# Row scores in units of three pairs across head groups, and another order of the first transfers, in a fused attention and feed-forward kernel

**Profiler page.** The page is one execution under the profiler, slowest core; times in us unless marked ns, Lnnn a source line. Parts: engine busy times, 40 slices in busy tenths (PEclk is TensorE's granted clock), DMA queues, the critical chain, the costliest instruction groups (busy, mean ns, idle before and its releaser), DMA issues.

```text
span 1206.6 us, 18390 instructions
## 1 busy us (share of the span) xinstructions
PE 1164.8 (97%) x7321; PEld 803.8 (67%) x7321; DVE 784.3 (65%) x1150; ACT 499.9 (41%) x664; POOL 552.5 (46%) x497
## 2 busy tenths in 40 slices
PE   5689999999999999999999999999999999999997
PEld 3244777657785677747776577756778577775886
DVE  5957764677747777377765777467764777748513
ACT  3466412762138511565116631276213851156311
POOL 1347523564237632475225752356423763246433
PEclk8579999999999999999999999999999999999999
DMA  8961323413224312323234132342222432132000
GB/s 301 340 182 31 125 69 90 106 71 105 72 55 107 140 58 49 89 73 140 71 75 115 57 119 61 73 107 85 91 72 55 107 140 67 41 77 67 1 1 18
DMA packets 44893, 111.72 MB, mean 93 GB/s; under 512 B 8001, under 2 KB 19649, under 8 KB 44737
## 3 DMA queue, kind: packets, MB, share of 16 engines
q1 hardware_dynamic: 39808, 97.94, 28.5%
q10 hardware_dynamic: 4992, 12.54, 3.1%
HBM read 88.95 MB, written 21.50 MB: 92 GB/s over the span
## 4 chain that ended last, share of the span: by engine, by line
PE 89%; DMA 5%; POOL 2%; issue 2%; DVE 1%; ACT 1%; ACTq 0%; SPq 0%; POOLq 0%; DVEq 0%
PE PS L1172 53%; PE PS L1089 10%; PE PS L1108 6%; PE PS L1058 6%; PE PS L1001 5%; PE PS L1115 3%; DMA g_raw<-h1T_dram 2%; PE PS L1121 2%; PE PS L1018 2%; DMA g_raw<-h2T_dram 1%; POOL diag_probs L524 1%; PE PS L1137 1%; PE PS L1273 1%; DMA x_tok<-x_dram 0%; POOL rstd L537 0%
## 5 line engine op out<-in xcount | busy, mean ns | idle before, releaser
L745 DVE TENSOR_REDUCE neg_max<-PS 128x3 f32<-128x1536 f32 x168 | 257.6, 1575 | 65.3 <-PE PS L1058 65.3
L647 ACT ACTIVATE probsT<-PS 128x1024 f32<-128x1024 f32 x256 | 248.1, 1021 | 79.3 <-PE PS L1089 79.3
L511 POOL TENSOR_TENSOR hidA_lo<-hidA_full,hidA_hi 128x512 fp32r<-128x512 f32 x128 | 174.1, 1360 | 231.7 <-DVE hidA_hi L964 186.8
L1172 PE MATMUL PS<-hidA_hi,g 128*128 128x512 f32 x512 | 205.6, 402 | 0.4 <-POOL hidA_lo L511 0.4
L1172 PE MATMUL PS<-hidC_hi,g 128*128 128x512 f32 x512 | 203.9, 398 | 0.0
L1172 PE MATMUL PS<-hidA_lo,g 128*128 128x512 f32 x512 | 200.0, 391 | 0.0
L1172 PE MATMUL PS<-hidC_lo,g 128*128 128x512 f32 x512 | 199.8, 390 | 0.0
L524 POOL TENSOR_TENSOR diag_probs<-probsT,mask 128x512 f32<-128x512 f32 x120 | 157.0, 1313 | 60.8 <-PE PS L1172 31.1
L511 POOL TENSOR_TENSOR hidC_lo<-hidC_full,hidC_hi 128x512 fp32r<-128x512 f32 x64 | 82.4, 1287 | 198.5 <-DVE hidC_hi L964 198.5
L1089 PE MATMUL PS<-stacks 66*128 66x512 f32 x512 | 153.8, 423 | 4.2 <-ACT probsT L647 4.2
L668 ACT ACTIVATE hidC_full<-PS,scales 128x512 f32<-128x512 f32 x64 | 44.2, 690 | 240.0 <-PE PS L1172 240.0
(11 more groups left out here) (122 smaller groups left out, 1595.0 us busy)
## 6 DMA issues: line engine op xcount, KB each, us to landing
stacks<-qk_rows SPq DMA_DIRECT2D x124, 256.0 KB
stacks<-qk_rows SPq DMA_DIRECT2D x246, 128.0 KB
qk_rows<-qk_hi SPq DMA_DIRECT2D x16, 512.0 KB, 2.6
qk_rows<-qk_lo SPq DMA_DIRECT2D x16, 512.0 KB, 3.0
xT_sb<-xT_dram SPq DMA_DIRECT2D x8, 512.0 KB, 4.1
g_raw<-h1T_dram ACTq DMA_DIRECT2D x4, 1024.0 KB, 15.4
g_raw<-h2T_dram ACTq DMA_DIRECT2D x4, 1024.0 KB, 13.6
x_tok<-x_dram SPq DMA_DIRECT2D x8, 512.0 KB, 5.1
```

What stands on the lines that cost most here:

```text
L511: nc.gpsimd.tensor_tensor(lo[:, m, :], full[:, m, :], hi[:, m, :], ALU.subtract).then_inc(lo_done, 1)
L647: nc.scalar.activation(PT[:, s % RING, 2 * pair:2 * pair + 2, :], PS[:, 2 * pair:2 * pair + 2, :], ACT.Exp, scale=SCALE).then_inc(exp_done, 1)
L745: nc.vector.tensor_reduce(NEGM[:, group // 2, at + lo:at + hi], PS[:, 3 * side:3 * side + hi - lo, :], AX.X, ALU.max, negate=True).then_in ...
L1172: ins = nc.tensor.matmul(out, d if swapped else w, w if swapped else d, start=(k == 0 and part == 0), stop=(k == kts - 1 and part == 1))
```

**Timings so far.**

| | us |
|---|---|
| median of 3 runs | 1209.21 (1206.0 to 1213.03) |
| the profiled execution | 1208.37 |
| its span | 1206.6 |
| TensorE busy in the span | 1164.8 (97%) |
| VectorE busy | 784.3 (65%) |
| ScalarE busy | 499.9 (41%) |
| GpSimd busy | 552.5 (46%) |
| TensorE idle ahead of the first row scores, ended by the stack's transfer | 7.5 |
| TensorE idle in row scores for maxima of the start | 10.5 in 9 waits |
| TensorE idle ahead of transposed scores, ended by ScalarE | 4.2 in 1 wait |

**Computes.**

```python
q, k, v = (x @ W.T + b for each of q, k, v)      # 16 heads of 16 features
p = softmax(q @ k.T / sqrt(512)) * triu(ones)    # mask behind the softmax
x = layernorm(x + layernorm(x + p @ v) * gamma + beta)
h = silu((x @ w1.T) * s1) * ((x @ w2.T) * s2)    # hidden size 1024
h = gelu((h @ h1.T) * s1h)                       # layer 2
h = gelu((h @ h2.T) * s2h)                       # layer 3
x = layernorm(x + (h @ w3.T) * s3)
```

**Modification.**

- In sequences from the second on, the 32 pairs are taken in 11 units of three (the last of two). A unit may span two head groups, and unit 5 (pairs 15 to 17) spans the two halves of the maxima. The units run at steps 4, 12, ... 44 and 58, 66, ... 90 of layers 2 and 3; the second turn is at step 100, not 108.
- The maxima of a half are ordered by side, then by pair, so `load_max` reads them back in another pattern.
- At the start the loads of the second stack wait until the first stack has arrived. The five transfers of constants (identity, scales, gamma, beta, s3) move on ScalarE's queue from right behind the first stack's loads to behind the loads of weight pairs 2 to 4.
- `LATE` is 6, not 4: VectorE tests and rounds six pieces, ScalarE and GpSimd 16, not 18. VectorE takes them pair by pair.
- In the first attention the store of the second half of the maxima comes ahead of the loads of transposed stack 2, and the load of the next `xT` behind that stack.

```diff
--- before.py
+++ after.py
@@ -29,7 +29,7 @@
 PIECE = 1024
 EARLY = 2
 AHEAD = 3
-LATE = 4
+LATE = 6
 WARM_UP = 2
 SCALE = 1.0 / float(S) ** 0.5
 HUGE = 1e30
@@ -44,8 +44,9 @@
 MAXES = H * QT // 2
 SAFE_SQUARES = 1e34
 FIRST_UNITS = H
-SPANS = ((0, 3), (3, 6), (6, 8))
-UNITS = NQUAD * len(SPANS)
+PAIRS = NQUAD * 2 * QT
+UNIT_PAIRS = 3
+UNITS = -(-PAIRS // UNIT_PAIRS)
 X2_CUT = 3 * P
 KB = 1024
 
@@ -232,8 +233,9 @@
             return ((layer - 2) * HT + m) * HT + k
 
 
-        UNIT_AT = {4 + 8 * u + 6 * (u // (UNITS // 2)): u for u in range(UNITS)}
-        TURN_AT = {54: 0, 108: 1}
+        BEHIND_TURN = -(-PAIRS // 2 // UNIT_PAIRS)
+        UNIT_AT = {4 + 8 * u + 6 * (u // BEHIND_TURN): u for u in range(UNITS)}
+        TURN_AT = {54: 0, 100: 1}
         GUARD_AT = {2: 0, 5: 1}
 
 
@@ -254,6 +256,14 @@
         def units_of(b):
 
             return UNITS if b else FIRST_UNITS
+
+        def units_through(b, group):
+
+            return -(-2 * QT * (group + 1) // UNIT_PAIRS) if b else 4 * (group + 1)
+
+        def unit_pairs(unit):
+
+            return range(UNIT_PAIRS * unit, min(UNIT_PAIRS * unit + UNIT_PAIRS, PAIRS))
 
         def after_units(engine, s, b, count, per_unit=1):
 
@@ -326,9 +336,9 @@
                     if transposed:
                         after(sp, scoredT, b, n, back)
                     else:
-                        after_units(sp, scored, b, (group - 1) * units_of(b) // NQUAD)
+                        after_units(sp, scored, b, units_through(b, group - 2))
                 elif transposed:
-                    after_units(sp, scored, b, (group + 3 if b else group + 1) * units_of(b) // NQUAD)
+                    after_units(sp, scored, b, units_through(b, group + 2 if b else group))
                 else:
                     after(sp, scoredT, b, n, back)
                 if group == 0 and not transposed:
@@ -352,11 +362,13 @@
 
             def load_max(b, group):
 
-                    if group % 2 == 0:
-                        after(sp, max_stored, b, 32, 16 * (group // 2 + 1))
-                    sp.dma_start(ST_f[SPLIT:ROWS, group % 2, 0, :, :],
-                                 max_rows[:, group * QUAD * S:(group + 1) * QUAD * S].rearrange(
-                                     "r (h s) -> r h s", h=QUAD)).then_inc(stack_in[group % 2], 16)
+                half, place = divmod(group, 2)
+                if place == 0:
+                    after(sp, max_stored, b, 32, 16 * (half + 1))
+                sp.dma_start(ST_f[SPLIT:ROWS, group % 2, 0, :, :].rearrange("r (side pair) s -> r side (pair s)", pair=2),
+                             max_rows[:, half * MAXES * P:(half + 1) * MAXES * P].rearrange(
+                                 "r (side place e) -> place r side e", side=2, place=2)[place]).then_inc(
+                                     stack_in[group % 2], 16)
 
             def store_rows(b):
 
@@ -436,6 +448,7 @@
                 load_q_rows(sp, first_stack, 0, r1, stack_in[0])
             sp.wait_ge(k_stored, 2 * 16)
             load_k_rows(sp, first_stack, 0, 0, stack_in[0])
+            sp.wait_ge(stack_in[0], LOADS_S)
             load_stacks(0, 1, False)
             for g in range(2, NQUAD):
                 load_rows(lambda rows: RST_f[rows, g - 2, :, :], g, first_rows_in[g - 2])
@@ -447,14 +460,18 @@
 
             def attention(b, first, last):
 
-                if not last:
+                def load_xT():
                     after(sp, v_proj, b, QT, QT)
                     sp.dma_start(XT[:], xT[(b + 1) * D:(b + 2) * D, :].rearrange("(t p) s -> p t s", p=P)).then_inc(xT_in, 16)
+
+                if not last and not first:
+                    load_xT()
                 if first:
                     sp.dma_start(X[:], x[b * S:(b + 1) * S, :].rearrange("(t p) d -> p t d", p=P)).then_inc(x_in, 16)
+                    store_max(b, 1)
                     load_stacks(b, 2, True)
-                    store_max(b, 1)
                     load_max(b, 2)
+                    load_xT()
                     load_stacks(b, 3, True)
                     load_max(b, 3)
                     store_rows(b + 1)
@@ -685,16 +702,16 @@
                 square_qk(0, n)
             act.wait_ge(k_stored, 2 * 16)
             load_k_rows(act, first_stack, 0, 1, stack_in[0])
-            act.dma_start(ID[:], ident).then_inc(consts_in, 16)
-            act.dma_start(SC[:], scales.rearrange("p (n t) -> p n t", n=4)).then_inc(consts_in, 16)
-            for t, src in ((GAM, gamma), (BET, beta), (S3, s3)):
-                act.dma_start(t[:], src.rearrange("(a d) -> a d", a=1).to_broadcast([P, D])).then_inc(consts_in, 16)
             for n in range(BEFORE):
                 sum_lost(n)
                 if n == 2 * EARLY - 1:
                     act.wait_ge(stack_in[0], LOADS_S)
                     for pair in range(EARLY, EARLY + AHEAD):
                         load_pair(pair)
+                    act.dma_start(ID[:], ident).then_inc(consts_in, 16)
+                    act.dma_start(SC[:], scales.rearrange("p (n t) -> p n t", n=4)).then_inc(consts_in, 16)
+                    for t, src in ((GAM, gamma), (BET, beta), (S3, s3)):
+                        act.dma_start(t[:], src.rearrange("(a d) -> a d", a=1).to_broadcast([P, D])).then_inc(consts_in, 16)
                 elif n % 2 and n >= 2 * EARLY and n // 2 + AHEAD < len(PIECES) // 2:
                     load_pair(n // 2 + AHEAD)
             act.wait_ge(consts_in, 16 * N_CONSTS)
@@ -738,19 +755,20 @@
 
                 after_units(dve, scored, b, unit + 1)
                 if b:
-                    group, span = divmod(unit, len(SPANS))
-                    lo, hi = SPANS[span]
+                    pairs = unit_pairs(unit)
+                    cuts = sorted({pairs.start, max(pairs.start, min(PAIRS // 2, pairs.stop)), pairs.stop})
                     for side in range(2):
-                        at = (group % 2 * 2 + side) * 2 * QT
-                        nc.vector.tensor_reduce(NEGM[:, group // 2, at + lo:at + hi],
-                                                PS[:, 3 * side:3 * side + hi - lo, :], AX.X, ALU.max,
-                                                negate=True).then_inc(maxed, 1)
+                        for lo, hi in zip(cuts, cuts[1:]):
+                            half, first = divmod(lo, PAIRS // 2)
+                            at, bank = side * PAIRS // 2 + first, UNIT_PAIRS * side + lo - pairs.start
+                            ins = nc.vector.tensor_reduce(NEGM[:, half, at:at + hi - lo], PS[:, bank:bank + hi - lo, :],
+                                                          AX.X, ALU.max, negate=True)
+                        ins.then_inc(maxed, 1)
                     return
                 i, half = divmod(unit, 2)
                 for side in sides:
-                    h = i // 2 * QUAD + i % 2 + 2 * side
-                    at = h % (H // 2) * QT + 2 * half
-                    nc.vector.tensor_reduce(NEGM[:, h // (H // 2), at:at + 2],
+                    at = side * PAIRS // 2 + i % 4 * QT + 2 * half
+                    nc.vector.tensor_reduce(NEGM[:, i // 4, at:at + 2],
                                             PS[:, bank + 2 * side:bank + 2 * side + 2, :], AX.X, ALU.max,
                                             negate=True).then_inc(maxed, 1)
 
@@ -912,10 +930,11 @@
                 if not first:
                     last_norm(b)
                 if first:
-                    for n in range(LATE):
+                    for n in range(0, LATE, 2):
                         test_late(n)
-                    for n in range(LATE):
+                        test_late(n + 1)
                         round_late(n)
+                        round_late(n + 1)
                     dve.wait_ge(lost_summed, BEFORE)
                     dve.wait_ge(late_summed, LATE)
                     nc.vector.tensor_reduce(LOST1[:], LOST[:, 0:len(PIECES)], AX.X, ALU.add).then_inc(lost_row_summed, 1)
@@ -1022,12 +1041,17 @@
 
             def row_scores(b, unit, behind_turn=False, banks=(0,)):
 
-                group = unit // (units_of(b) // NQUAD)
-                if unit % (units_of(b) // NQUAD) == 0:
-                    if b == 0 and group >= 2:
-                        pe.wait_ge(first_rows_in[group - 2], LOADS_S)
-                    else:
-                        after_stack(pe, b, group, False)
+                if b:
+                    pairs = unit_pairs(unit)
+                else:
+                    pairs = range(2 * unit, 2 * unit + 2)
+                for n in pairs:
+                    group = n // (2 * QT)
+                    if n % (2 * QT) == 0:
+                        if b == 0 and group >= 2:
+                            pe.wait_ge(first_rows_in[group - 2], LOADS_S)
+                        else:
+                            after_stack(pe, b, group, False)
                 if unit == 0:
                     after(pe, qk_biased, b, 2 * DT, 2 * DT)
                     if b == 0:
```

(25 more changed lines are left out.)

**Effect.** New time over old: 0.9973, so close to no change.

| | before | after |
|---|---|---|
| median, us | 1208.37 (20 runs, 1205.08 to 1213.03) | 1205.25 (20 runs, 1201.37 to 1208.7) |
| ratio to before | | 0.9973, 95% interval 0.9962 to 0.9984 |
| the profiled execution, us | 1208.37 | 1205.9 |
| its span, us | 1206.6 | 1204.0 |

A forecast was written before the change was run, and what follows sets the result against it. TensorE was taken as the bound in layers 2 and 3; -2.8 us from fewer units and +0.9 us at the start gave -1.9 us, rounded up a little for an earlier landing to 1206.5 us, range 1200 to 1211 us.

The forecast's parts named there:

- The saving of one unit per sequence: Layers 2 and 3: each unit costs 0.40 us whatever its size; eleven for twelve in seven stacks save 2.8 us.
- The constants behind three weight pairs: Start: constants queue behind three weight pairs, land at an estimated 46 us; unit 8 and all behind it slip 5 us.
- the shorter test on ScalarE: Start, LATE 6: ScalarE sums one weight pair less before the exponentials, so TensorE's wait of 4.15 us can go.
- The first stack alone: Start: loading the first stack alone may begin the scores some 1.5 us sooner.
- The sum: Whole kernel: -2.8 us from units and +0.9 us at the start give -1.9 us, rounded up a little to 1206.5 us.
- the wait of 4.15 us for ScalarE: Start: TensorE waited 4.15 us for exponentials, resuming at 68.30 us; with LATE 6 that wait can go.
- Two more weight pieces on VectorE: VectorE's late pieces, six with LATE 6: the forecast's sum has no term for them.

**Why the prediction was right.**

**The saving of one unit per sequence: right, and the main cause.** It was said that a unit (one visit of row scores between the products of layers 2 and 3) costs 0.40 us besides its pairs, and that eleven units for twelve save 2.8 us in seven sequences. Layers 2 and 3 of a sequence took 71.57 us for 72.01, 0.44 us less, 3.1 us in seven. The kernel ran at 0.9973 of the time before (interval 0.9962 to 0.9984); its median fell from 1208.37 to 1205.25 us, by 3.1 us. With only the units changed and the old start put back, the kernel ran at 0.9974 (0.9957 to 0.999). With sixteen units of two pairs, the same number of products, it ran at 1.011 (1.0084 to 1.0137), and layers 2 and 3 took 73.80 us, 0.45 us for each unit more. The term was short by 0.04 us a unit: it was read from the product before a unit to the second behind it, with ordinary steps rounded from 0.227 to 0.23 us, and the next few products still start slightly late.

What the unit pays for is, by these rows, the change of shape between full products and score products on 64 rows. Around a unit of two pairs in the sixteen-unit kernel 161.63 - 160.32 = 1.31 us pass, where two products and two pairs at 0.227 us each and nothing else would take 0.91 us. A visit alone does not cost that: the second turn of the maxima also waits on VectorE's signal and also goes between two products, but it uses all 128 rows. TensorE's timeline in the changed kernel:

```profile
195.83 0.39 PE L1191 MATMUL PS<-hidC_lo,g 128*128 128x512 f32 x1
196.06 0.27 PE L1094 MATMUL PS<-ident_sb,neg_max 128*128 128x128 f32 x1
...
196.40 0.40 PE L1191 MATMUL PS<-hidC_lo,g 128*128 128x512 f32 x1
```

From the product before it to the second behind it 0.57 us pass, 0.12 us more than two steps, and that holds the transpose itself. No run put full-height products in the units' place, so the share of the shape in the 0.40 us is read from this one kind of visit. The Trainium skill, TensorEngine Tiling (Array Packing), section Key Properties, says that changing the tiling mode drains TensorE. By that rule the cost goes by the number of changes and not by the products, and these runs agree, with 0.44 to 0.45 us for the two changes of one unit.

**The constants behind three weight pairs: right in the wait and its size, with luck in the time of landing.** It was said that they land at 46 us, that unit 8 waits for them, and that this slip of 5 us takes the gain of the shorter test on ScalarE and a little more. Unit 8 started at 46.12 us behind a wait of 6.86 us for the last constant, 5.2 us later than before, and the second step of transposed scores came at 68.35 us against 68.30. With the constants issued ahead of those weights unit 8 started at 40.81 us and the second step at 63.80 us. So nothing else held it. The last constant landed 20.1 us after its issue (25.98 to 46.08 in the chain of waits), where before none took over 7.9 us. The 46 us came out by two misses that cancelled. It was read from the third weight pair, there at 47.30 us before, and was to be a little sooner; in the changed kernel ScalarE began that pair at 37.18 us, 10.1 us sooner, and the constants took 8.9 us more behind it, which the forecast had put at nothing. The Trainium skill, DMA: Bandwidth & Descriptors, section Queues, rings and completion order, says that each DMA engine consumes the descriptors of a ring in order; the trace agrees, as the small transfers came behind the large ones ahead of them.

**The first stack alone: half right.** The first scores did start 1.7 us sooner (21.95 for 23.62 us). That this alone would bring all later scores forward was wrong: the second stack was requested later and unit 4 waited 3.01 us for it, to start at 32.11 us against 31.90 before. The sum did not show the miss, since the wait for the constants came behind it.

**The sum.** Forecast for the start was +0.9 us, from a slip of 5 us at unit 8 less the wait of 4.15 us for ScalarE. Unit 8 slipped 5.2 us and that wait went, but up to the second step the start measured +0.05 us. The sum had left out a second wait, that of the product right behind unit 8. TensorE's timeline, before and then after:

```profile
43.12 0.19 PE L1074 MATMUL PS<-ones_f,qk_square_sum 128*1 128x1 f32 x2 [0.95 <-DVE neg_max L753]
```

```profile
47.27 0.19 PE L1093 MATMUL PS<-ones_f,qk_square_sum 128*1 128x1 f32 x2
```

VectorE had caught up while TensorE stood still for the constants, so these 0.95 us went too. In the profiled executions the first sequence then ended its attention 1.5 us later, and the clock had risen later (near 80 us for 76 us); no run ties that to the change. The interval of the kernel with the old start (0.9957 to 0.999) and that of the whole change (0.9962 to 0.9984) lie on each other, so the net worth of the start is zero within about 2.4 us. The forecast of 1206.5 us was nearer than its own sum: from the median known then, 1209.21 us, the summed gain of 1.9 us gives 1207.3 us, and the forecast took off another 0.8 us for constants that land sooner than 46 us, while they landed at 46.08. That part was luck. The measured 1205.25 us stands beside a median before of 1208.37 us in twenty runs.

**Two more weight pieces on VectorE, put at nothing in the sum: right here, and not with the old order.** With six late pieces in the old order, all tests first and then all roundings, and nothing else changed, the second step of transposed scores came 4.0 us sooner and the transposes of x2 behind the first attention only 1.0 us sooner, at a ratio of 0.9979 (0.9962 to 0.9995). VectorE was rounding until 83.7 us. In the changed kernel, which takes the pieces pair by pair, its last piece was done at 78.6 us and TensorE had no such wait. With the pieces pair by pair and the constants ahead of the weights, TensorE's step came as early (63.80 us, against 64.30 with the old order) and VectorE began the last pair's tests at 74.98 us (74.53), and yet VectorE was done at 78.5 us. That speaks for the order of the pieces, which no run changed alone.

**What to carry to other kernels.**

Where small products on part of the rows are slipped between full ones, count the changes of shape, not the products: each visit cost 0.44 us here, so fill every PSUM bank that the visit can have, also across groups. When transfers are reordered, follow the smallest one that something waits for: with 464 KB of constants behind 3 MB of weights, the wait for them was 6.86 us and undid all that the shorter test had gained. And a wait that is taken away at one engine is worth only what the next holder allows, so look for it in the same stretch before adding the whole wait to the sum.

**What the hardware showed unexpectedly.**

- The clock's rise does not keep a fixed distance to TensorE's work. The second step of transposed scores, from where TensorE hardly pauses, started at 68.30 us before and at 68.35 us after; the granted clock rose at 76 and near 80 us. The difference is 1.5 us at the end of the first attention, half of the whole gain, between two starts that are alike. With six late pieces in the old order it fell back to half at 113.5 us behind a wait of 1.97 us; in the kernel before it stayed at full behind one of 1.82 us at the same place.
- GpSimd's mask product and VectorE's casts of weights hold each other up, and whichever starts second is shown longer. Alone a mask took 1.29 us and a cast 0.67 to 0.68 us. In the kernel before, a cast began 0.04 us behind a mask:

```profile
78.38 1.29 POOL L524 TENSOR_TENSOR diag_probs<-probsT,mask 128x512 f32<-128x512 f32 x1 [1.63 <-ACT probsT L647]
78.42 1.79 DVE L901 CAST w<-w_raw 128x1024 fp32r<-128x1024 f32 x1
```

It ended 0.54 us behind the mask's end. In the kernel with six late pieces in the old order, a mask began 0.04 us behind a cast, and the next cast behind that mask:

```profile
79.09 0.68 DVE L901 CAST g<-g_raw 128x1024 fp32r<-128x1024 f32 x1
79.13 1.79 POOL L524 TENSOR_TENSOR diag_probs<-probsT,mask 128x512 f32<-128x512 f32 x1 [0.52 <-ACT probsT L647]
79.69 1.77 DVE L901 CAST g<-g_raw 128x1024 fp32r<-128x1024 f32 x1
```

Three of its six casts were lengthened so, by 3.3 us together, and three masks by 0.44 to 0.54 us each. The Trainium skill, SBUF — State Buffer, section Who interferes with whom, says that copies and casts of VectorE in a two-port mode can contend with GpSimd for a shared pair of ports; these rows agree with that, each time at the cost of the one that came second.
